# Roots on ScalarE, 32-bit output projections, two stack buffers and a new order in a fused three-layer kernel

## What was changed

- The roots move from GpSimd to ScalarE, as exp(-0.5 ln(.)), with one table set loaded by hand for all functions. The lengths are taken from PSUM: ScalarE squares the q and k projections there, and VectorE scales them out of PSUM in one instruction, so the unscaled copy is gone.
- The three output projections (wo, a_wo, f_wo) use 32-bit operands in one matmul in place of three 16-bit ones; the splits of these weights, of oT, aoT and of the hidden layer are dropped. In unit 0 the cross-attention projections are 32-bit as well, straight from the loaded ctxT.
- The relative-bias table comes expanded as an input; it was built by a matmul and stored to DRAM.
- GpSimd splits wk, wv, wq and f_wi, f_loraB, and takes the low halves of a_wq and a_wv.
- kst and qst have two buffers, by the unit's parity; the mask is placed by VectorE. ctxT has two buffers and x1 has three.
- The a_ steps and the x_ steps use banks of their own in the units before the last; in the last unit the part of the feed-forward that needs no routing (f_base) is issued ahead of it. keep_warm is gone, and warm_up stands first.
- All five ORDER lists are new. Weights are laid out so that a load reads long rows; a_v is computed by batch row.

```diff
-            def store_table():
-                sp.wait_ge(sem["set_dve"], 1)
-                sp.dma_start(table_ap, reltab).then_inc(sem["table_stored"], 16)
...
             def stack_k_in(u):
-                sp.wait_ge(sem["scores_done"], at("scores_done", u - 1, XTILES // 2))
+                if seen(u - 2):
+                    sp.wait_ge(sem["scores_done"], at("scores_done", u - 2, XTILES // 2))
                 sp.wait_ge(sem["k_out"], at("k_out", u - 1, 16))
-                get(kst[0:32], k_hbm, 0, "k_stacked")
-                get(kst[32:96], k_hbm, 0, "k_stacked")
+                get(kst[0:32, u % 2], k_hbm, 0, "k_stacked")
+                get(kst[32:96, u % 2], k_hbm, 0, "k_stacked")
...
-            def stack_mask(u):
-                sp.wait_ge(sem["mask_scaled"], at("mask_scaled", u, 1))
-                if seen(u - 1):
-                    sp.wait_ge(sem["scores_done"], at("scores_done", u - 1, XTILES // 2))
-                sp.dma_start(kst[MASK_ROW:P].rearrange("p n b k -> p n (b k)"),
-                             negm[:].unsqueeze(1).broadcast_to([32, XPAIRS, BU * TK])).then_inc(sem["mask_stacked"], 16)
...
+            def x_place_mask(u):
+                dve.wait_ge(sem["mask_scaled"], at("mask_scaled", u, 1))
+                if seen(u - 2):
+                    dve.wait_ge(sem["scores_done"], at("scores_done", u - 2, XTILES // 2))
+                nc.vector.tensor_copy(kst[MASK_ROW:P, u % 2].rearrange("p n b k -> p n (b k)"),
+                                      negm[:].unsqueeze(1).broadcast_to([32, XPAIRS, BU * TK]))\
+                    .then_inc(sem["mask_placed"], 1)
...
             def x_out(u):
...
-                    last = mm3(ps_o[:, 0:D], lambda k: oT[:, k, g].rearrange("p b q -> p (b q)"),
-                               lambda k: wo[:, k, g, :], g == 0, g == KD - 1)
+                    last = mm(ps_o[:, 0:D], oT[:, g], wo[:, g, :], start=g == 0, stop=g == KD - 1)
...
             def a_out(u):
-                for c in range(APAIRS):
-                    mm3(ps_a[1][:, 0:D], lambda k: aoT[:, k, c, :], lambda k: a_wo[:, k, c, :], c == 0, False)
+                for c in (4, 5, 6, 7, 0, 1, 2, 3):
...
+                    mm(ps_a[1][:, 0:D], aoT[:, c, :], a_wo[:, c, :], start=c == 4, stop=False)
...
             def f_y(u):
...
-                    last = mm3(ps_y(u)[:, 0:D], lambda k: hT[:, k, c, :], lambda k: f_wo[:, k, c, :],
-                               c == 0, c == FC - 1)
+                    last = mm(ps_y(u)[:, 0:D], f_h[:, c, :], f_wo[:, c, :], start=c == 0, stop=c == FC - 1)
...
+            def f_base(n):
+                pe.wait_ge(sem["f_turned_copied"], at("f_turned_copied", LAST, 2))
...
+                f_biases(LAST, n)
+                for j in range(4):
+                    f_shared(LAST, n, j)
...
-            def keep_warm(n):
-                if n == 0:
-                    pe.wait_ge(sem["av_copied"], at("av_copied", LAST, 2))
-                for _ in range(4):
-                    mm(ps_o[:], wq[:, 0, 0, 0:P], wq[:].rearrange("p k c n -> p (k c n)")[:, 0:512], start=True, stop=True)
...
+            def a_length(u, which, n):      # ScalarE
+                step = 2 * which + n
+                act.wait_ge(sem["a_sumsq"], at("a_sumsq", u, step + 1))
+                ln = a_len[:, which, 8 * n:8 * n + 8]
+                go(ln, ln, ACT.Ln, bias=tiny[:]).then_inc(sem["a_len"], 1)
+                act.wait_ge(sem["a_len"], at("a_len", u, 2 * step + 1))
+                go(ln, ln, ACT.Exp, scale=-0.5).then_inc(sem["a_len"], 1)
-            def a_length(u, which, n):      # GpSimd
...
-                ts(ln, ln, 1e-24, None, ALU.max).then_inc(sem["a_len"], 1)
-                pool.wait_ge(sem["a_len"], at("a_len", u, 2 * step + 1))
-                tt(ln, ln, half[:, 0:8], ALU.pow).then_inc(sem["a_len"], 1)
...
             def a_unit(u, which, n):        # VectorE
...
-                tt(a_raw[:, which, heads], a_raw[:, which, heads],
-                   a_len[:, which, heads].unsqueeze(2).broadcast_to([P, 8, AD]), ALU.mult)\
+                stt(a_raw[:, which, heads], a_len[:, which, heads].unsqueeze(2).broadcast_to([P, 8, AD]), DOWN / SHORTEST,
+                    ps_proj(u, "kq"[which], n)[:].rearrange("p (h d) -> p h d", h=8), ALU.min, ALU.mult)\
                     .then_inc(sem["a_unit"], 1)
...
+SPLITS = {0: ("pool", "pool"), 1: ("pool", "pool"), 2: ("pool", "pool"), 4: ("act", "pool"), 5: ("act", "dve"),
+          6: ("act", "pool"), 8: ("act", "dve"), 9: ("pool", "pool"), 10: ("pool", "pool"), 12: ("pool", "pool")}
```

The start of TensorE's new order, up to the first scores of unit 1:

```diff
+    warm_up x_turn.0 x_k.0.0 x_q.0 x_k.0.1 x_sel_q.0 x_sel_k.0 x_sel_k.1 x_sel_q.1 x_sel_k.2 x_sel_k.3 x_sel_q.2
+    x_scores.0.0 x_v.0.0 x_scores.0.1 x_sel_k.4 x_sel_k.5 x_v.0.1 x_turn_probs.0.0 x_scores.0.2 x_sel_q.3 x_sel_k.6
...
+    x_turn_probs.0.6 x_k.1.1 x_turn_inv.0 x_turn_probs.0.7 null_turn x_pv.0.2 x_spread_inv.0 x_pv.0.3 x_v.1.0
+    x_out.0 null_project a_turn.0.0 x_v.1.1 x_turn.2 a_turn.0.1 a_k.0.0 a_k.0.1 a_q.0.0 a_q.0.1 x_q.2 a_v.0.0
+    a_v.0.1 a_turn_kq.0.0.0 x_k.2.0 a_turn_kq.0.0.1 a_turn_kq.0.1.0 a_turn_kq.0.1.1 x_scores.1.0 x_k.2.1
```

More of the change, by code:

```diff
@@ L39 @@
 BIAS_ROWS = 36
+RSQRT_SET = 6
+SHORTEST = 1e-12
 EPS = 1e-5
@@ L266, in split @@
             return sb(name, [shape[0], 2, *shape[1:]], F16)
-        wq, wk, wv, wo = (split(n, [P, KD, D]) for n in ("wq", "wk", "wv", "wo"))
+        wq, wk, wv = (split(n, [P, KD, D]) for n in ("wq", "wk", "wv"))
+        wo = sb("wo", [P, KD, D])
         a_wq, a_wk, a_wv = (split(n, [P, KD, INNER]) for n in ("a_wq", "a_wk", "a_wv"))
-        a_wo = split("a_wo", [P, APAIRS, D])
-        f_wi, f_wo = split("f_wi", [P, KD, FF]), split("f_wo", [P, FC, D])
+        a_wo = sb("a_wo", [P, APAIRS, D])
+        f_wi, f_wo = split("f_wi", [P, KD, FF]), sb("f_wo", [P, FC, D])
         f_loraB, f_zw = split("f_loraB", [P, FF]), split("f_zw", [P, KD, P + E])
@@ L280, in build @@
         nulls = part["null_k"][0:AH * NNULL, :]
+        dist, slopes = part["dist"], part["slopes"]
         lower = part["lower"].rearrange("p (e f) -> p e f", e=E)
@@ L304, in build @@
         o_all = sb("o_all", [P, KD, BU, 2, TQ])
-        o_sum = o_all[:, :, :, 0, :]
-        oT = split("oT", [P, KD, BU, TQ])
-        x1 = sb("x1", [P, 2, D])
+        oT = sb("oT", [P, KD, BU * TQ])
+        x1 = sb("x1", [P, 3, D])
         a_x, a_n = sb("a_x", [P, D]), sb("a_n", [P, D])
@@ L325, in build @@
         a_mx, a_sum = sb("a_mx", [P, AH]), sb("a_sum", [P, AH])
-        apT, aoT = stage[:, 0:INNER].rearrange("p (h t) -> p h t", h=APAIRS), split("aoT", [P, APAIRS, P])
+        apT, aoT = stage[:, 0:INNER].rearrange("p (h t) -> p h t", h=APAIRS), sb("aoT", [P, APAIRS, P])
         pN, nv = sb("pN", [P, P], F16), sb("nv", [P, D], F16)
@@ L379, in sel_copied, with ps_z @@
                 engine.wait_ge(sem[name], count)
+        def ps_z(u):
+            return ps_p[0] if u == LAST else ps_f
         def ps_h(u, n):
-            return ps_s if u == LAST and n == 1 else ps_f
+            return (ps_o, ps_s)[n] if u == LAST else ps_f
         def ps_y(u):
             return ps_t if u == LAST else ps_f
-        table = nc.dram_tensor("table", [XH, DIAGS], F32)
-        table_ap = table.ap()
         k_hbm = nc.dram_tensor("k_hbm", [KD, 2, P, BU * TK], F16)
@@ L415, in build, with parts, split_done @@
         pieces = [("wkT", 0, D, wk), ("wvT", 0, D, wv), ("wqT", 0, D, wq), ("woT", 0, D, wo),
-                  ("a_wq", 0, INNER, a_wq), ("a_wkv", 0, INNER, a_wk), ("a_wkv", INNER, INNER, a_wv),
-                  ("a_wo", 0, D, a_wo), ("f_zwT", 0, P + E, f_zw), ("f_wiT", 0, FF, f_wi),
-                  ("f_loraB", 0, FF, f_loraB), ("f_woT", 0, D, f_wo)]
-        POOL_SPLIT = {8: 0, 9: 6, 10: 9, 11: 15}
+                  ("a_wq", 0, INNER, a_wq), ("a_wk", 0, INNER, a_wk), ("a_wv", 0, INNER, a_wv),
+                  ("a_wo", 0, D, a_wo), ("f_zwT", 0, P + E, f_zw), ("f_wiT", 0, FF, f_wi[:, :, 0]),
+                  ("f_loraB", 0, FF, f_loraB), ("f_woT", 0, D, f_wo), ("f_wiT", FF, FF, f_wi[:, :, 1])]
         raw = a_raw[:].rearrange("p n h d -> p (n h d)")
-        lent_wo = f_wo[:].rearrange("p k c n -> p (k c n)").bitcast(F32)
+        wk32, wv32, wq32 = (raw[:, 512 * n:512 * (n + 1)].rearrange("p (c n) -> p c n", c=KD) for n in range(3))
+        lent_wo = f_wo[:].rearrange("p c n -> p (c n)")
         lent_wi = f_wi[:].rearrange("p k c n -> p (k c n)").bitcast(F32)
-        lent_h = f_h[:].rearrange("p c t -> p (c t)")
-        lent_aS = aS[:].rearrange("p h k -> p (h k)")
-        places = [(raw[:, 512 * n:512 * (n + 1)], 0) for n in range(4)] + [
-            (a_work[:], 0), (lent_wo, 0), (lent_wi, 0), (raw, 4), (lent_h, 0), (stage[:], 0), (lent_aS, 0), (stage[:], 10)]
-        def null_v():
-            return f_n[:].rearrange("p (c m) -> p c m", c=APAIRS).unsqueeze(2).broadcast_to(
-                [P, APAIRS, 4, AH * NNULL])
+        lent_zr = zr[:].rearrange("p m e r -> p (m e r)")
```

(168 more changed lines are left out.)

705 lines of the change are left out of this document (321 added, 384 removed).

## What the kernel has to compute

```python
# x (64, 64, 256), ctx (64, 256, 256); every layer adds to x
x = x + xattn(ctx, layernorm(x))       # 16 heads of 16; q @ k + rel_bias[bucket(k - q)], key mask, softmax, @ v, @ Wo.T
x = x + attn(layernorm(x))             # a second layernorm inside; 16 heads of 64; q and k each divided by their
                                       # length and scaled; 2 null keys/values; alibi, causal; softmax; @ Wout
x = x + ffn(layernorm(x))
# ffn: top-2 of 8 experts share wi, wo; expert e adds lora_B[e] @ lora_A[e] to wi:
#   out += gate_e * (relu(h @ wi.T + bi + (h @ A_e.T) @ B_e.T) @ wo.T + bo)
# a root: l2norm(t) = t / max(sqrt(sum(t * t)), 1e-12);  layernorm = (x - m) / sqrt(v + 1e-5)
```

## Where the time went without the edit

| what | value |
|---|---|
| time, median of 3 runs | 247.26 us (245.56 to 249.83) |
| span of the profiled execution, slowest core | 246.6 us |
| TensorE matmul busy | 204.5 us (83%), 2249 matmuls |
| VectorE busy | 178.7 us (72%) |
| ScalarE busy | 153.1 us (62%) |
| GpSimd busy | 88.3 us (36%) |
| TensorE busy from 22 to 62 us | 31.6 of 40 us |
| TensorE busy from 104 to 222 us | 108.9 of 118 us |
| TensorE busy from 190 to 247 us, keep_warm's 13.6 us among it | 51.5 of 57 us |
| granted TensorE clock from 44 to 62 us | 0.60 to 0.78 of full speed |
| granted TensorE clock from 104 us on | 1.00 |

### One profiled run, no edit

How to read it: one execution, slowest core, us unless ns; L and a number is a source line. 1 busy time by engine, 2 the same in 40 slices (tenths; PEclk the granted TensorE clock), 3 DMA queues, 4 the chain that set the end, 5 groups by cost and what they waited for, 6 DMA issues and landing times.

```text
span 246.6 us, 5739 instructions; the slowest of 8 cores (241.1 to 246.6 us)
## 1 busy us (share of the span) xinstructions
PE 204.5 (83%) x2249; PEld 138.9 (56%) x2249; DVE 178.7 (72%) x467; ACT 153.1 (62%) x374; POOL 88.3 (36%) x102
## 2 busy tenths in 40 slices
PE   1288886778579985489998698999989989898998
PEld 0044344456335654257666686677766766766475
DVE  0438869576848678797999886798897899755532
ACT  2426999751589973688888388975748545350130
POOL 7000220495259991179640102491015640101000
PEclk9999999677889999999999999999999999999999
DMA  4959995791718318600017500000000000000000
GB/s 130 251 130 297 208 368 168 214 189 26 148 52 239 126 46 194 152 0 3 0 57 183 126 3 4 1 3 23 3 3 0 3 23 3 0 3 23 1 0 24
DMA packets 14155, 21.11 MB, mean 86 GB/s; under 512 B 1024, under 2 KB 10928, under 8 KB 14128
## 3 DMA queue, kind: packets, MB, share of 16 engines
q1 hardware_dynamic: 14128, 20.74, 31.9%
HBM read 16.79 MB, written 2.90 MB: 80 GB/s over the span
## 4 chain that ended last, share of the span: by engine, by line
PE 30%; DVE 26%; DMA 17%; ACT 16%; issue 5%; SPq 3%; POOL 2%; DVEq 0%; ACTq 0%; POOLq 0%
DMA ctxT<-in_ctxT 5%; ACT S L1111 4%; DMA kst<-negm 3%; DMA bias<-table 3%; DMA qst<-q_hbm 3%; DMA k_hbm<-kT 3%; DVE S L1401 3%; PE ps_f L582 2%; PE ps_f L584 2%; PE ps_f L583 2%; ACT pT L1127 2%; DVE a_wo L1323 2%; PE ps_p L582 2%; PE ps_t L755 2%; DVE a_raw L1485 2%
## 5 line engine op out<-in xcount | busy, mean ns | idle before, releaser
L1111 ACT ACTIVATE S<-S,x_nmx 128x256 f32<-128x256 f32 x64 | 32.4, 510 | 7.3 <-DVE x_nmx L1401 7.2
L1401 DVE CUSTOM_DVE_ANT_0 S<-ps_s,bias 128x256 f32<-128x256 f32 x64 | 25.4, 419 | 12.9 <-PE ps_s L739 8.7
L1744 POOL TENSOR_TENSOR a_len<-a_len,half 128x8 f32<-128x8 f32 x16 | 27.6, 1724 | 1.3
L755 PE MATMUL ps_t<-ident,S 128*128 128x128 f32 x128 | 21.2, 291 | 5.3 <-ACT pT L1127 3.3
L1127 ACT ACTIVATE pT<-ps_t 128x512 f32<-128x512 f32 x32 | 19.1, 596 | 3.5 <-PE ps_t L755 3.4
L755 PEld LDWEIGHTS ps_t<-ident,S 128*128 128x128 f32 x128 | 15.3, 148 | 9.6 <-ACT S L1111 6.2
L739 PE MATMUL ps_s<-kst,qst 128*128 128x256 f16 x64 | 12.8, 283 | 8.0 <-DVE x_nmx L1401 3.8
L1750 POOL TENSOR_TENSOR aN<-aS,a_sum 128x128 f32<-128x128 f32 x4 | 3.7, 935 | 35.4 <-DVE a_sum L1523 35.4
L1711 POOL TENSOR_SCALAR a_rs<-a_mv 128x1 f32<-128x1 f32 x8 | 1.8, 225 | 34.3 <-DVE a_mv L1329 34.3
L605 PE MATMUL ps_o<-wq 128*128 128x512 f16 x56 | 13.6, 379 | 0.0
L1111 ACT ACTIVATION_READ_ACCUMULATOR S<-S,x_nmx 128x1 f32 x64 | 12.7, 198 | 0.0
(11 more groups left out here) (335 smaller groups left out, 699.3 us busy)
## 6 DMA issues: line engine op xcount, KB each, us to landing
ctxT<-in_ctxT SPq DMA_DIRECT2D x4, 512.0 KB, 5.7
k_hbm<-kT SPq DMA_DIRECT2D x3, 512.0 KB, 3.2
kst<-k_hbm SPq DMA_DIRECT2D x3, 512.0 KB, 7.3
kst<-negm SPq DMA_DIRECT2D x4, 256.0 KB, 4.9
bias<-table SPq DMA_DIRECT2D x4, 256.0 KB, 10.8
a_work<-in_a_wq SPq DMA_DIRECT2D x1, 1024.0 KB, 9.2
f_wo<-in_a_wkv SPq DMA_DIRECT2D x1, 1024.0 KB, 13.5
f_wi<-in_a_wkv SPq DMA_DIRECT2D x1, 1024.0 KB, 17.1
```

The costliest lines, as they stand in the source:

```text
L755: last = turn(ps_t[:, (t % 2 * 2 + c) * P:(t % 2 * 2 + c + 1) * P], S[:, t % S_BUFS, c * P:(c + 1) * P], ident[:])
L1111: go(S[:, t % S_BUFS, :], S[:, t % S_BUFS, :], ACT.Exp, bias=x_nmx[:, t:t + 1], scale=-1.0, accum_out=x_sum[:, t:t + 1]).then_inc(sem["exp ...
L1401: nc.vector.tensor_tensor_reduce(out=S[:, t % S_BUFS, :], in0=ps_s[:, t % 2 * TK:(t % 2 + 1) * TK], in1=bias[:, pair, :], scale=-1.0, scal ...
L1744: tt(ln, ln, half[:, 0:8], ALU.pow).then_inc(sem["a_len"], 1)
```

## Timing with the edit

Change in run time: -1.0%.

The changed kernel takes 245.28 us (median of 4 runs, 243.54 to 246.05) beside 247.99 us for the kernel before: ratio 0.990, 95% interval 0.985 to 0.994. 225 us were forecast, 214 to 238, so only 2.7 us of the expected 22 came. In the changed kernel all eight cores had a low granted clock in all four executions (means of 0.853 to 0.874), where the kernel before, in the 14 executions run beside the experiments, had no core under 0.952; that is part of what is to be explained.

A forecast was written before the change was run, and what follows sets the result against it. TensorE was taken to bound the middle, other engines and DMAs the first 104 us and the tail. Sum: 247.3 - 4 (start) - 8 (unit 0) - 3 (buffers) - 3 (roots, splits) - 4 (tail) = 225 us, range 214 to 238.

The forecast's parts named there:

- Start: Before the first scores: with the table as an input and unit 0 on 32-bit operands, some 4 us less.
- Unit 0: Attention-weight splits in unit 0's chain (a_wk 2.2 us, a_wo 1.8 + 4.2 us) dropped or moved later: 8 us gained.
- Middle: From 104 to 222 us TensorE is busy 108.9 of 118 us, so little is gained beyond removed TensorE work.
- Two buffers and roots: Between units: two buffers for mask and stacks, perhaps 3 us; moved roots and splits off VectorE and ScalarE, 3 us.
- Tail: From 233.0 us: two thirds of first matmuls move into routing time, hidden-layer split goes; net of slower projections, 4 us.
- 32-bit projections "slower": In the tail: slower 32-bit projections stand against the gain there, inside its 4 us, with no size of their own.
- The way to a slower end: From 190 us TensorE without keep-warm falls to 1.2 GHz, costing some 30 us: about 255 us; chance 0.04.

## Review

### Why the prediction was wrong

**Main cause.** TensorE's granted clock. In the changed kernel it fell on every core to 0.81 of 2.4 GHz at about 14 us and stayed there for some 161 us. What that costs a core is seen with nothing else different: in one execution of the changed kernel without its warm-up matmuls, the cores at a mean clock of 0.985 to 0.992 took 223.4 to 225.4 us and those at 0.864 or 0.865 took 242.9 to 244.4 us, 19.0 us from the slowest to the slowest. What it costs the kernel, which is as slow as its slowest core, is less: with zeros for data, instruction for instruction the same, the clock did not fall to 0.81 and the kernel took 230.95 us, with zeros in the context and x of unit 0 alone 231.82 us. That is 13.5 to 14.3 us of the 20.3 us between the forecast of 225 us and the measured 245.3 us. The other 6 to 7 us were not taken apart. In those two runs the cores still fall to 1.2 GHz for short stretches (means of 0.955 to 0.992), and a measured time is some 1.8 us above the span of the slowest core (246.21 and 244.4 us without the warm-up).

**What lowers the clock.** The 0.81 is neither of the two levels of 1.2 and 2.4 GHz. Dense TensorE work on real data alone did not bring it: the kernel before is busy 108.9 us from 104 to 222 us at 1.00, and the core of 225.4 us is busy 73.8 of 75 us from 100 to 175 us at 1.00. Zeros in the context and x of unit 0 alone left no core at 0.81. Without the warm-up matmuls, behind which the first key projection runs at 2.4 GHz (four instructions in 1.88 us in place of 3.62), the fall at 14 us went, and two to six cores were low instead of eight. With unit 0's cross-attention projections on 16-bit operands again, 26 of 32 cores (four executions) stayed clear of the 0.81, and the two clear executions took 235.5 and 236.4 us; this also left TensorE idler at the start (busy 1.8 of 4 us from 20 to 24 us). So in these runs the fall of all eight cores at 14 us needed real data in unit 0 and the early warm-up. Whether it needs the 32-bit operands, or only a start as dense as theirs, is not shown. Ten 32-bit matmuls put into the kernel before at 27.6 us did not do it. By the Trainium skill, page TensorE: Matmul & The Clock Gate, Part 1, a peak-current limiter takes a die's clock to 13/16 (81.2%), depends on the data, and is not tripped by zeros. The traces agree: 0.81 with real data, none with zeros. The page lets it act on a whole die and last as long as the load. Here the measurement decides: in one execution cores 2 to 5 alone, half of each die, were low, and the clock came back at 176 us while TensorE was busy 21.9 of 22 us from 178 to 200 us.

**Start: some 4 us from the ready table and 32-bit operands.** Right in size: the first scores began at 16.9 us in place of 21.3, and the bias was first added at 18.0 in place of 22.0. It was this addition that waited for the table, not the first scores, as the prediction has it. The price was not seen: the start with these operands, at full clock, is where the clock came down.

**Unit 0: 8 us from splits that leave the chain.** Direction right, size too small. Start and unit 0 together were put at 12 us; the cross-attention of unit 0 ended 18.1 us earlier (43.1 for 61.2 us), 20.1 us earlier on a core at full clock (41.1 us). The term counts the split of a_wk (the self-attention's key weights, 2.2 us) as gained, but it only moved: it stands on the chain behind the cross-attention of unit 0, with 3.4 us. Other splits left this stretch that were not counted, and so did a low clock: the kernel before was granted 0.60 to 0.78 from 44 to 62 us, the new one on a core at full clock 1.00 from 20 to 58 us. How the 18 us divide was not measured.

**Middle: TensorE is nearly full there, so little changes.** This is the step that failed. It took the kernel before's clock of 1.00 for the new one, so the sum has no term for the clock. A stretch that TensorE fills pays every per cent of its clock: from 100 to 175 us a core at 1.00 did 942 matmuls, one at 0.81 did 810. The changed kernel was 19.9 us ahead of the kernel before after the self-attention of unit 0 and 1.9 us at the last cross-attention; a core at full clock was 24.3 and 17.8 us ahead there. So of the 18.0 us lost, 6.5 us are lost at full clock too, and the other 11.5 us are the clock's. With the waits for other engines removed, TensorE is 78% of the chain of waits, where it was 30%, and so the clock sets the time.

**Two buffers and roots: 3 and 3 us.** Not measured singly. At full clock the lead over the kernel before goes from 20.1 us (unit 0, cross-attention) to 24.3 (unit 0, self-attention) and 28.1 (unit 0, output), back to 17.8 (unit 3, cross-attention), and stands at 21.2 us at the end (222.8 us for 244.0 us). The two orders run the units past each other differently, so a step in this row is not the worth of one change.

**Tail: 4 us.** Right: from the last split of zT (the expert part's input) to the end it is 8.4 us in place of 11.9 us. The expert matmuls that remain behind the routing take 2.4 us (233.3 to 235.7 us).

**32-bit projections "slower".** Counted only in the tail. Each output projection of 8 chunks takes 3.6 to 3.7 us at full clock and 4.2 us at 0.81, where the 24 16-bit matmuls took 2.8 us. That is 0.8 us or more for each of the eight, some 7 us of TensorE in all at full clock. It stands against the lead in the stretches that TensorE fills; how much of the 6.5 us lost there at full clock it makes was not measured.

**The way to a slower end.** The prediction let the kernel end slower only by a fall to 1.2 GHz from 190 us on, for want of the keep-warm matmuls. It named the clock, but another level, place and reason. There is such a fall: from 200 to 222 us the slowest core was granted 0.77 on average and core 7 had 1.00; they ended at 243.3 and 239.3 us, so it is worth some 4 us at most, not 30. The 30 us were also too many by the prediction's own figures: without the keep-warm 38 of the 57 us are busy, so twice 38 us exceeds the stretch by 19 us if all idle time is filled. The larger loss had the other sense: the clock was lowered not where TensorE idled, but where it worked.

At constant clock the sum comes near for the cores that kept it: spans of 223.4 to 225.4 us beside the 225 us forecast. This is partly luck, since an undersized first term and the left-out cost of the 32-bit projections offset each other, and for the slowest core, even without the 0.81, it was 6 to 7 us short.

### What to carry to other kernels

On eight cores, a sum of durations holds only at the clock that the changed kernel is granted; when a change packs TensorE's work more densely, as this one did with 32-bit work on real data right at the start of all cores, price the stretches that TensorE fills at 0.81 as well. Read the clock of each core first: cores of one execution that part in clock and span are a controlled experiment for free, and the same program with zeros shows what the schedule is worth without the limit. The slowest core sets the time, so bringing most cores back to full clock gained nothing here (246.2 us with two to six low cores in each execution, 245.3 us with eight).

### What the runs showed of the hardware

- The granted clock fell in one step from 1.00 to 0.81 and stayed for some 161 us on all eight cores, and came back while TensorE was still full. Without the warm-up matmuls it fell at 55 to 59 us on four cores and came back at 215 to 219 us, again some 160 us later. The length is the same from two different starts; what sets it was not tested.
- Low cores came in pairs (2 and 3, 4 and 5, 6 and 7) in different combinations from execution to execution: without the warm-up 2, 4, 6, 4 and 2 low cores in five executions. Cores 0 and 1 kept their clock in all five.
- A 32-bit matmul with 256 columns stands in the trace as two instructions: the eight of one output projection are 16 in the trace, 3.71 us in all or 232 ns each at full clock, while 24 16-bit ones took 2.8 us or 117 ns each. One 32-bit matmul cost as much as four 16-bit ones, not three.
- Placing the mask for one unit by VectorE (32 x 4096, 16-bit) took 1.47 us on average, where the DMA had 7.7 us on the chain.

```profile
L1365 DVE COPY kst<-negm 32x4096 f16<-32x4096 f16 x4 | 5.9, 1468 | 0.6 <-POOL negm L1737 0.5
```
